# A router's product with its operands exchanged: weights held, normalised rows moving, logits turned back

## The diff under test

`router` exchanges the operands: a chunk of the router's weights (128 x 16) is held, and a chunk of the turned tile (128 x 128) moves. The product is [16 experts, 128 rows], in another part of the same PSUM bank. ScalarE copies it to SBUF (`keep_logits_turned`), and TensorE turns it back to [128 rows, 16] (`turn_logits`), after the second product of the same loop turn. VectorE reads the logits where it did. ScalarE's copy of a turned tile now waits for the exchanged product instead of the finished logits.

```diff
+        lg_t = part(work, 12432, [P])
...
+        lt_done, lt_kept, LT_FROM = k_max_turned, top_spread, 1
...
             def turned_xm(t):
                 act.wait_ge(xm_turned, t + 1)
                 if t >= 1:
-                    act.wait_ge(lg_done, t)
+                    act.wait_ge(lt_done, LT_FROM + t)
...
+            def keep_logits_turned(t):
+                act.wait_ge(lt_done, LT_FROM + t + 1)
+                if t >= 1:
+                    act.wait_ge(lg_done, t)
+                copy(lg_t[0:EE, :], bank[6][0:EE, P:2 * P]).then_inc(lt_kept, 1)
...
                 if t >= 2:
                     turned_xm(t - 2)
                 relu(t)
+                if t >= 2:
+                    keep_logits_turned(t - 2)
                 if t + 1 < TILES:
                     turned_hidden(t + 1)
             turned_xm(TILES - 2)
+            keep_logits_turned(TILES - 2)
             turned_xm(TILES - 1)
+            keep_logits_turned(TILES - 1)
...
                 if t >= 1:
                     pe.wait_ge(lg_ready, t)
-                product(bank[6][:, 0:EE], [xm_t[:, c, :] for c in range(KC)],
-                        [wr_sb[:, c, :] for c in range(KC)]).then_inc(lg_done, 1)
+                product(bank[6][0:EE, P:2 * P], [wr_sb[:, c, :] for c in range(KC)],
+                        [xm_t[:, c, :] for c in range(KC)]).then_inc(lt_done, 1)
+
+            def turn_logits(t):
+                pe.wait_ge(lt_kept, LT_FROM + t + 1)
+                pe.transpose(bank[6][:, 0:EE], lg_t[0:EE, :], ident[0:EE, 0:EE]).then_inc(lg_done, 1)
...
                 gin_down(t)
+                if t >= 2:
+                    turn_logits(t - 2)
                 if t >= 1:
                     turn_xm(t - 1)
             router(TILES - 2)
+            turn_logits(TILES - 2)
             turn_xm(TILES - 1)
             router(TILES - 1)
+            turn_logits(TILES - 1)
```

## What the kernel has to compute

```python
x = x + gnn(xn, edge_index, ...) + mix(xn, ...)       # xn = layernorm(x)
xm = layernorm(x)
for Wr, br, W1, b1, W2, b2 in (sp, fq):               # two banks, E = 8 experts each
    logits = xm @ Wr + br                             # [6250, 512] @ [512, 8]
    probs  = softmax(logits)
    expert = argmax(probs);  gate = probs[expert]
    y = y + gate * (gelu(xm @ W1[expert] + b1[expert]) @ W2[expert] + b2[expert])
x = x + y + gelu(xm @ Ws1 + bs1) @ Ws2 + bs2
```

## The kernel as it stood

| what | before |
|---|---|
| median of three runs | 2362.54 us |
| profiled execution, its own time | 2362.78 us |
| its span | 2361.1 us |
| TensorE matmul, busy | 2206.1 us (93%) |
| TensorE weight load, busy | 1350.9 us (57%) |
| VectorE, busy | 1382.7 us (59%) |
| ScalarE, busy | 590.1 us (25%) |
| GpSimd, busy | 1386.1 us (59%) |
| share of TensorE in the chain that ended last | 88% |

### Profiler output for the unedited kernel

One profiled execution on the slowest core, in us unless ns is written; L12 is line 12 of the kernel. 1 busy time (PEld: TensorE's weight loads), 2 busy tenths in 40 slices (PEclk: granted clock), 3 DMA queues, 4 the chain that ended last, 5 costly groups with the idle time before them and its releaser, 6 DMA issues.

```text
span 2361.1 us, 37240 instructions
## 1 busy us (share of the span) xinstructions
PE 2206.1 (93%) x10448; PEld 1350.9 (57%) x10449; DVE 1382.7 (59%) x2612; ACT 590.1 (25%) x1414; POOL 1386.1 (59%) x1360
## 2 busy tenths in 40 slices
PE   1599999999999999999999999999599999999998
PEld 0244444444444444444467777777377676776776
DVE  8566666666777766666545555444644435554554
ACT  6522222222111111211122222222122233332332
POOL 5677777777777777777722222210377735554554
PEclk7799999999999999999999999999699989999999
DMA  9888888888888878888644444445387577665664
GB/s 359 275 296 266 267 264 260 261 259 258 258 280 275 283 239 301 267 259 265 208 144 136 130 137 139 131 132 168 101 267 258 199 249 234 217 182 172 200 192 139
DMA packets 235053, 526.90 MB, mean 223 GB/s; under 512 B 45398, under 2 KB 54102, under 8 KB 234672
## 3 DMA queue, kind: packets, MB, share of 16 engines
q0 software_dynamic: 96416, 282.22, 38.8%
q1 hardware_dynamic: 138512, 243.14, 30.4%
HBM read 409.20 MB, written 149.76 MB: 237 GB/s over the span
## 4 chain that ended last, share of the span: by engine, by line
PE 88%; DMA 3%; DVE 3%; issue 2%; POOL 2%; ACT 1%; SPq 0%; DVEq 0%; POOLq 0%; ACTq 0%
PE bank L1022 60%; PE bank L1101 15%; PE bank L1143 7%; PE bank L1016 6%; DMA edge_node<-base_rows,work 1%; DMA work<-q_rows 1%; ACT arena L830 1%; ACT work L823 1%; DMA arena<-in_x_dram 1%; POOL work L726 0%; POOL work L707 0%; DVE work L1365 0%; DMA arena<-in_L_ffn_b_fq_dram 0%; DMA work<-xn_pair,edge_src 0%; POOL rstd L698 0%
## 5 line engine op out<-in xcount | busy, mean ns | idle before, releaser
L726 POOL DMA_INDIRECT work<-xn_pair,edge_src x882 | 920.8, 1044 | 284.4 <-issue 243.1
L1022 PE MATMUL bank<-arena,work 128*128 128x512 f32 (+1 forms) x2016 | 924.3, 597 | 21.1 <-ACT work L823 21.1
L1022 PEld LDWEIGHTS bank<-arena,work 128*128 128x128 f32 x2016 | 368.4, 191 | 389.3 <-issue 337.7
L1022 PE MATMUL bank<-work 128*128 128x128 f32 (+1 forms) x3164 | 455.8, 296 | 17.6 <-DVE work L1820 9.0
L1022 PEld LDWEIGHTS bank<-work 128*128 128x128 f32 x3164 | 401.1, 195 | 122.4 <-issue 118.1
L1402 DVE TENSOR_TENSOR arena<-bank,arena 128x512 f32 x392 | 270.3, 690 | 302.8 <-PE bank L1101 289.5
L1101 PE MATMUL bank<-work 128*128 128x512 f16 x1764 | 438.2, 380 | 8.2 <-issue 6.9
L823 ACT ACTIVATE work<-bank 128x512 f32<-128x512 f32 x410 | 239.3, 596 | 534.9 <-PE bank L1016 524.5
L1101 PEld LDWEIGHTS bank<-work 128*128 128x128 f16 x1764 | 172.3, 100 | 249.7 <-issue 122.9
L1016 PE MATMUL bank<-ident,work 128*128 128x128 f32 x1436 | 218.8, 276 | 33.5 <-DVE work L1764 17.1
L1016 PEld LDWEIGHTS bank<-ident,work 128*128 128x128 f32 x1436 | 176.5, 143 | 90.4 <-issue 51.3
(11 more groups left out here) (169 smaller groups left out, 1559.8 us busy)
## 6 DMA issues: line engine op xcount, KB each, us to landing
slot_x<-work SPq DMA_DIRECT2D x56, 515.0 KB, 4.9
work<-slot_x SPq DMA_DIRECT2D x112, 257.5 KB, 3.0
work<-xn_pair SPq DMA_DIRECT2D x95, 256.0 KB, 4.9
work<-xn_pair,edge_src POOLq DMA_INDIRECT x882, 4.5
q_rows<-work SPq DMA_DIRECT2D x49, 256.0 KB, 3.8
k_rows<-work SPq DMA_DIRECT2D x49, 256.0 KB, 3.4
work<-k_rows SPq DMA_DIRECT2D x49, 256.0 KB, 4.2
work<-q_rows SPq DMA_DIRECT2D x49, 256.0 KB, 4.3
```

The costliest lines, as they stand in the source:

```text
L726: pool.indirect_dma_start(out=to, out_offset=None, in_=xn_pair[:, :], in_offset=bass.IndirectOffsetOnAxis(ap=index, axis=0), bounds_check= ...
L1022: last = pe.matmul(to, s, m, start=c == 0, stop=c == len(stationary) - 1)
```

## Forecast, written ahead of the run

The prediction took TensorE to bound the kernel: +0.18 us a turn times 49 is 8.8 us, plus about 1 us in the drain, sums to +9 to +10 us. It predicted 2371.5 us, range 2367 to 2382.

## On the chip

The edit cost 1.3% of the run time.

The changed kernel took 2390.7 us (median of four runs, 2389.08 to 2393.83) against 2361.92 us before (four runs, 2356.81 to 2363.12): slower by the ratio 1.0128, 95% interval 1.0108 to 1.0147. That is 28.8 us where some 10 were forecast. The profiled execution of the changed kernel took 2389.08 us, its span 2387.3 us.

The account below looks back on a forecast made before the run.

Parts of the forecast that it names:

- The direction: Whole kernel: slower, by +9 to +10 us; chance of slower by over 0.2%: 0.87.
- 0.07 us more for the router: Router in each loop turn: eight records moving 128 columns at 0.112 us each take 0.89 us instead of 0.82.
- 0.11 us for the turning back: New turning back of the logits in each loop turn: costs one turning, 0.11 us (0.44 us for four).
- the upper part of its range: Range 2367 to 2382 us: upper part allowed for a drain of TensorE where the held block's shape changes.
- the forecast 0.18: Each loop turn: router and turning back together add 0.18 us, times 49 is 8.8 us.
- The loop's other terms: Loop turn: router's eight records at 0.89 us, 0.07 us more, and the turning back at 0.11 us.
- 49 turns: Loop: whatever TensorE gains or loses in a turn of 9.56 us counts 49 times.
- ScalarE's copy is off the path: Loop turn: the 0.31 us copy has almost 5 us to finish in, so TensorE doesn't wait for it.
- The drain: After the last router: copy, turning, two handovers, and an earlier tile's logits delaying the last residual, about 1 us in all.

## Looking back

### Why the prediction was wrong

The direction was right, the size was not: some 10 us were forecast, with 2382 us as the upper end, and 2390.7 us came, 28.8 us more than before.

- **Main cause.** The exchange gives TensorE held blocks of other shapes (16 columns in the router, 16 rows in the turning back of the logits) between blocks of 128 x 128. So the shape changes four times a loop turn, and each change costs about 0.10 us on the engine that bounds the stage. A loop turn took 9.75 us with no change of shape (both small blocks filled up to 128 x 128 with columns and rows that nobody reads), 9.94 with two (only the block of the turning back filled), 10.14 with the four of this kernel, and 10.77 with ten (the products of router and neighbour sum issued by turns). The slope is 0.10 us per change. Filling both blocks, with every product and handover kept, brought 2390.7 us down to 2371.8, and 45 turns of the loop from 456.3 us to 438.6, where the kernel before took 430.0. By turns, but with both blocks filled, they took 438.2 us: the order by itself costs nothing.
- **The step that failed** was to take the cost of a record from records that hold 128 x 128 before and behind, 0.07 us more for the router and 0.11 us for the turning back, and to put nothing for going from one shape to another. The forecast named such a stop only as a reason for the upper part of its range, without a term. By the runs that term is 10.14 - 9.75 = 0.39 us a turn, over twice the forecast 0.18, and 17.7 of the 26.3 us that the 45 turns lost.
- **The loop's other terms held.** With the shapes kept equal the router's eight records took 0.89 us and the turning back 0.11, just as reckoned; the turn took 9.75 us (9.74 reckoned), and 45 turns were 8.6 us longer than before. (The forecast counted 49 turns; the router runs in 47 turns of the loop and twice in the drain.) So the exchange loses time even without any change of shape: a router record that moves 128 columns took 0.11 us from start to start instead of 0.10 with 16, at the same held width, and the turning back is extra. That this kernel came out at 2371.8 us, next to the 2371.5 forecast for the change, is partly chance: against the kernel before that ran beside it, at 2360.31 us, it lost 11.5 us, and the same kernel by turns lost 8.5.
- **That ScalarE's copy is off the path held.** It ended at 1406.76 in the turn shown, 4.5 us ahead of the turning back.
- **The drain was put too high**, at about 1 us. From the last router's start to VectorE's sum of its logits, with the copy and the turning back in between, it took 2.57 us instead of 1.92, 0.65 us more; over the whole drain it was 0.43 us, as the turning in front ran at a granted clock of 0.95 instead of 0.50 and gave 0.45 us back, which the forecast had not seen.

The Trainium skill has a rule on the page "TensorEngine Tiling (Array Packing)", section "Key Properties": changing the tiling mode drains TensorE. The traces fit it, with 0.10 us a change; that a held block of 16 columns or of 16 rows is another tiling mode here is an inference, as no record names a mode. What the traces show directly is that the first weight load of the new shape starts with its matmul instead of about 0.1 us ahead of it; whether the rest of the array also has to empty first, or the load alone is held back, was not told apart. Nor was it tried which widths between 16 and 128 count as another shape.

### What to carry to other kernels

Where TensorE is the bound, count how often the shape of the held block changes, not only the columns that are held and moved: about 0.10 us went with each change here, and more than half of it (0.24 of 0.39 us a turn) stands with the neighbours of the small blocks, whose own records can look unaltered (the first product's still show 3.74 us, while the next group starts after 3.67 us instead of 3.57). A small held block between full ones can be cheaper when it is filled up to 128 x 128 with columns or rows that nobody reads; filling both gave back 17.7 of the 26.3 us lost in the loop here, though the kernel before stayed the fastest. Read the cost from one group's start to the next one's, and look whether the first weight load runs ahead of its matmul.

### What was not expected of the hardware

- A smaller turning was slower than a whole one: from the start of turning 16 rows to the next group's start, a change of shape, it took 0.16 us; of a whole 128 x 128 block, among equals, 0.11 us.
- A weight load of 16 columns took about 96 ns (0.77 us for eight) against 192 ns for 128 columns in the list of groups, yet the router got no faster by it: its eight records took 0.89 us with the block filled and 0.98 us, one change of shape included, without.
- f16 and f32 matmuls into two PSUM banks by turns cost nothing measurable, so long as all of them held 128 x 128: turns of 9.74 us with and 9.75 without the alternation.
